# Routing of a mixture: places in slots, bf16 compares, DRAM rows by partition, sum in PSUM

**Trace summary.** The page is one execution under the profiler, slowest core; times in us unless marked ns, Lnnn a source line. Parts: engine busy times, 40 slices in busy tenths (PEclk is TensorE's granted clock), DMA queues, the critical chain, the costliest instruction groups (busy, mean ns, idle before and its releaser), DMA issues. The chain is left out here.

```text
span 927.2 us, 16522 instructions
## 1 busy us (share of the span) xinstructions
PE 745.1 (80%) x6055; PEld 492.4 (53%) x6055; DVE 671.2 (72%) x1189; ACT 380.1 (41%) x678; POOL 382.1 (41%) x551
## 2 busy tenths in 40 slices
PE   0578987899989997678964977599999998985593
PEld 0356457788869985356533634244444443553362
DVE  7889878999877798889631348789999995361232
ACT  3223750112126602122701524078888888360251
POOL 3444016887871320445063536233333333107253
PEclk9989999999999999989976989589999999998697
DMA  3000000000000001400111123664000000011113
GB/s 84 0 1 1 1 0 1 2 1 1 1 1 2 1 1 28 143 1 1 37 49 25 42 71 110 172 118 77 10 10 9 10 10 10 7 47 51 18 41 114
DMA packets 33397, 30.28 MB, mean 33 GB/s; under 512 B 6599, under 2 KB 27655, under 8 KB 33319
## 3 DMA queue, kind: packets, MB, share of 16 engines
q1 hardware_dynamic: 29678, 22.37, 9.6%
q0 software_dynamic: 2944, 6.04, 2.7%
q10 hardware_dynamic: 696, 0.82, 0.4%
HBM read 16.89 MB, written 10.35 MB: 29 GB/s over the span
## 5 line engine op out<-in xcount | busy, mean ns | idle before, releaser
L2243 DVE TENSOR_REDUCE blockmax<-c_bank 128x8 f32<-128x1024 f32 x144 | 173.2, 1220 | 21.2 <-PE c_bank L2374 17.1
L2304 ACT ACTIVATE PT<-c_bank 128x1024 f32<-128x1024 f32 x144 | 146.9, 1027 | 36.7 <-PE c_bank L2396 34.4
L2410 PE MATMUL c_bank<-PT,V 128*9 128x256 f32 (+1 forms) x1408 | 86.9, 344 | 3.7 <-ACT OT L2296 2.6
L2367 PE MATMUL c_bank<-KA,QA 48*128 48x128 bf16 (+3 forms) x608 | 60.6, 284 | 24.1 <-DMA KA<-PT 8.8
L2193 POOL TENSOR_SCALAR_AFFINE_SELECT PT<-PT 128x256 f32<-128x256 f32 x128 | 49.3, 408 | 69.8 <-ACT PT L2304 69.4
L1007 PE MATMUL sums<-prod,ident 128*128 128x128 f32 x512 | 66.5, 285 | 9.5 <-DVE prod L1080 8.9
L1007 PEld LDWEIGHTS sums<-prod,ident 128*128 128x128 f32 x512 | 61.1, 196 | 17.0 <-DVE prod L1080 13.4
L1551 POOL DMA_INDIRECT routed_results<-results_m,target_m x46 | 44.8, 973 | 58.5 <-DVE results_m L1809 54.9
L400 PE MATMUL gu_f<-gu_wT,xqT_f 128*128 128x352 f32 x128 | 49.8, 536 | 13.5 <-DVE h_f L320 11.1
L2396 PE MATMUL c_bank<-QA,KA 51*128 51x128 bf16 (+3 forms) x480 | 57.1, 301 | 0.7 <-DVE blockmax L2243 0.7
L1832 DVE TENSOR_TENSOR r_h_m<-r_silu_m,m_bank_m 128x256 f32<-128x256 f32 x46 | 19.4, 421 | 51.0 <-ACT r_silu_m L1732 48.7
(11 more groups left out here) (379 smaller groups left out, 1790.3 us busy)
## 6 DMA issues: line engine op xcount, KB each, us to landing
scaled_rows<-xs_m SPq DMA_DIRECT2D x8, 256.0 KB, 2.2
back_m<-routed_results SPq DMA_DIRECT2D x8, 256.0 KB, 3.6
qk_parts_dram<-PT SPq DMA_DIRECT2D x8, 256.0 KB, 2.7
qk_parts_dram<-PT SPq DMA_DIRECT2D x4, 384.0 KB, 3.5
QA<-qk_parts_dram SPq DMA_DIRECT2D x6, 256.0 KB, 4.6
KA<-qk_parts_dram SPq DMA_DIRECT2D x6, 256.0 KB, 6.4
m_gu<-in_rt_gate SPq DMA_DIRECT2D x1, 1024.0 KB, 5.8
m_gu<-in_rt_up SPq DMA_DIRECT2D x1, 1024.0 KB, 8.3
```

Source lines behind the costliest of these rows:

```text
L2243: nc.vector.tensor_reduce(blockmax[:, h % 2, :, HALFQ * n:HALFQ * (n + 1)], slot_of((1, m)).rearrange("p b (n c) -> p b n c", c=P), AX.X, ...
L2304: nc.scalar.activation(PT[:, u % PRING, :, :], slot_of((0, u)), ACT.Exp, scale=SCALE).then_inc(s_pt, 1)
L2367: ins = nc.tensor.matmul(out[:, b, n * P:end * P], QA[at, h, PLACE[i] * P:(PLACE[i] + 1) * P], KA[at, h, spot * P:(spot + end - n) * P], s ...
L2410: ins = nc.tensor.matmul(O[32 * g:32 * g + DH + 1, f * P:f * P + n], V[:, b, j, h, :], PT[:, u % PRING, b, o:o + n], start=(a % len(VALUES ...
```

**Old kernel.**

| | us |
|---|---|
| median of 3 runs | 931.83 (927.16 to 932.23) |
| profiled execution | 928.89 |
| its span | 927.2 |
| busy PE / DVE / ACT / POOL | 745.1 / 671.2 / 380.1 / 382.1 |
| scaled_rows<-xs_m, 256 KB, issue to landing (median) | 2.2 |
| back_m<-routed_results, 256 KB, issue to landing (median) | 3.6 |

**Task.**

```python
x = x + 0.5 * ffn0(layernorm(x));  x = x + attn0(layernorm(x));  x = x + 0.5 * ffn0(layernorm(x))
x = x + 0.5 * moe(layernorm(x));   x = x + attn1(layernorm(x));  x = x + 0.5 * moe(layernorm(x))

def moe(hidden):                       # 8 experts, inner size 256
    logits = x @ gate_w
    top_id, score = argmax(logits), sigmoid(max(logits))
    xs = x * score
    g, u = xs @ rt_gate[e], xs @ rt_up[e]          # for every expert e
    y = (silu(g) * u) @ rt_down[e]
    routed = y of the expert top_id                 # one expert for each token
    shared = (silu(x @ sh_gate) * (x @ sh_up)) @ sh_down
    return shared + routed
```

**Patch.** The places are counted in units of one slot (1/128 for a row), so that the slot comes from one rounding and the number of slots of an expert from one addition. The factors for slots and lanes become bf16 arrays with the tile as the innermost index, compared with full-size constants, and the second factor moves from GpSimd to VectorE. A token's DRAM row is partition * 16 + tile instead of tile * 128 + partition, so each partition's rows of a group are contiguous. The factor 0.5 moves to the copy of each result. In the first mixture the residual and the returned rows are added in PSUM by identity matmuls, VectorE measures there, and ScalarE copies the sum to the residual.

```diff
 # constants (GpSimd, one time, in the stage before)
-        nc.gpsimd.memset(self.ones[:, :], 1.0)
+        nc.gpsimd.memset(self.ones[:, :], UNIT)
+        for t, base, step in ((self.slots, 0, 1), (self.lanes, -255, 4)):
+            ins = nc.gpsimd.iota(t[:, :, :], pattern=[[step, t.shape[1]], [0, TILES]], base=base, channel_multiplier=0, ...)
+        nc.gpsimd.tensor_scalar(self.lanes[:, :, :], self.lanes[:, :, :], 1.0 / 512.0, None, ALU.mult)
...
-    return dram.rearrange("(t p) c -> p t c", p=P)
+    return dram.rearrange("(p t) c -> p t c", t=TILES)
...
-        in_slot = f("in_slot", [P, TILES, SLOTS])
-        number = f("number", [P, TILES, 2, SLOTS], BF16)
-        in_lane = f("in_lane", [P, TILES, P], BF16)
+        in_slot = f("in_slot", [P, SLOTS, TILES], BF16)
+        number = f("number", [P, 2, SLOTS, TILES], BF16)
+        in_lane = f("in_lane", [P, P, TILES], BF16)
...
 # GpSimd
-                pool.wait_ge(s_slot, 1)
-                nc.gpsimd.tensor_tensor(number[:, :, 1, :], in_slot[:, :, :], wide(moe.full[:, :], [P, TILES, SLOTS]), ALU.mult
-                                        ).then_inc(s_number, 1)
...
 # TensorE
-                        pe.wait_ge(s_lane, t // GROUP + 1)
-                        ins = nc.tensor.matmul(numbers, in_lane[:, t, :], number[:, t].rearrange("p a s -> p (a s)"),
+                        pe.wait_ge(s_lane, t // (TILES // 2) + 1)
+                        ins = nc.tensor.matmul(numbers, in_lane[:, :, t], number[:, :, :, t].rearrange("p a s -> p (a s)"),
...
                 if out is None:
+                    pe.wait_ge(s_h, SLOTS)
+                    pe.wait_ge(s_hT, SLOTS)
+                    for g in range(4):
+                        nc.tensor.matmul(bank[:, g, :], k.ident[:, :], group_of_x(g), start=True, stop=False, skip_group_check=True)
+                    pe.wait_ge(s_res, SLOTS)
                     pe.wait_ge(s_stored, 16 * SLOTS)
-                    keep_busy(k, gu[:, 0, :], 5)
+                    keep_busy(k, bank[:, 4, :], 3)
+                    for g in range(4):
+                        pe.wait_ge(s_back[g], 16)
+                        nc.tensor.matmul(bank[:, g, :], k.ident[:, :], back[:, 4 * g:4 * g + 4, :]...,
+                                         start=False, stop=True, skip_group_check=True).then_inc(s_added, 1)
...
 # ScalarE
-                nc.scalar.activation(number[:, :, 0, :], in_slot[:, :, :], ACT.Identity, scale=moe.next[:, 0:1]).then_inc(s_number, 1)
+                nc.scalar.activation(number[:, 0], in_slot[:, :, :], ACT.Identity, scale=moe.row[:, 0:1]).then_inc(s_number, 1)
...
+                if out is None:
+                    for g in range(4):
+                        act.wait_ge(s_measured, g + 1)
+                        nc.scalar.copy(group_of_x(g), bank[:, g, :])
...
 # VectorE
-                    ch.link(nc.vector.tensor_tensor(more[:, :, :], wide(upto[:, :, TILES - 1], ET),
-                                                    moe.full[:, :].unsqueeze(1).to_broadcast(ET), ALU.is_gt))
-                    ch.link(nc.vector.tensor_reduce(needed[:, :], more[:, :, :], AX.X, ALU.add))
-                    ch.link(nc.vector.tensor_tensor_scan(ends[:, :], moe.ones[:, 0:EXPERTS], needed[:, :], 0.0, ALU.mult, ALU.add))
-                    ch.link(nc.vector.tensor_tensor(begins[:, :], ends[:, :], needed[:, :], ALU.subtract))
+                    ch.mark(nc.vector.tensor_scalar(needed[:, :], upto[:, :, TILES - 1], BELOW_HALF, TO_WHOLE, ALU.add, ALU.add))
+                    ch.link(nc.vector.tensor_tensor_scan(ends, needed[:, :], moe.to_whole[:, :], 0.0, ALU.add, ALU.add))
...
-                    ch.link(nc.vector.tensor_copy(whole[:, :], spot[:, :]))
-                    ch.link(nc.vector.tensor_scalar(whole[:, :], whole[:, :], -P, None, ALU.bitwise_and))
-                    ch.link(nc.vector.tensor_copy(high[:, :], whole[:, :]))
+                    ch.link(nc.vector.tensor_scalar(high[:, :], spot[:, :], TO_WHOLE, -TO_WHOLE, ALU.add, ALU.add))
+                    nc.vector.tensor_tensor(in_slot[:, :, :], moe.slots[:, :, :], high[:, :].unsqueeze(1).to_broadcast([P, SLOTS, TILES]),
+                                            ALU.is_equal).then_inc(s_slot, 1)
                     ch.link(nc.vector.tensor_tensor(low[:, :], spot[:, :], high[:, :], ALU.subtract))
...
-                    for t in range(TILES):
-                        ins = nc.vector.tensor_scalar(in_lane[:, t, :], moe.lane[:, :], low[:, t:t + 1], None, ALU.is_equal)
+                    nc.vector.tensor_tensor(number[:, 1], in_slot[:, :, :], moe.ordinal[:, :].unsqueeze(1).to_broadcast([P, SLOTS, TILES]),
+                                            ALU.mult).then_inc(s_number, 1)
+                    for g in range(2):
+                        at = slice(g * TILES // 2, (g + 1) * TILES // 2)
+                        nc.vector.tensor_tensor(in_lane[:, :, at], moe.lanes[:, :, at], low[:, at].unsqueeze(1).to_broadcast(
+                            [P, P, TILES // 2]), ALU.is_equal).then_inc(s_lane, 1)
...
-                    nc.vector.tensor_copy(results[:, j, :], y[:, j % 2, 0:D]).then_inc(s_res, 1)
+                    nc.vector.tensor_scalar(results[:, j, :], y[:, j % 2, 0:D], 0.5, None, ALU.mult).then_inc(s_res, 1)
...
                 for g in range(4):
-                    dve.wait_ge(s_back[g], 16)
-                    nc.vector.scalar_tensor_tensor(xr, back[:, 4 * g:4 * g + 4, :]..., 0.5, xr, ALU.mult, ALU.add).then_inc(s_added, 1)
                     if out is None:
                         dve.wait_ge(s_added, g + 1)
-                        k.tile_stats(4 * g, 4)
+                        for t in range(4 * g, 4 * g + 4):
+                            ins = nc.vector.bn_stats(k.stats[:, t, :], bank[:, g, (t % 4) * D:(t % 4 + 1) * D])
+                        ins.then_inc(s_measured, 1)
+                    else:
+                        dve.wait_ge(s_back[g], 16)
+                        nc.vector.tensor_tensor(group_of_x(g), group_of_x(g), back[:, 4 * g:4 * g + 4, :]..., ALU.add).then_inc(s_added, 1)
```

More of the change, by code:

```diff
@@ L1415 @@
 HALVES = INNER // P
+UNIT = 1.0 / P
+BELOW_HALF = 255.0 / 512.0
+TO_WHOLE = 1.5 * 2.0 ** 23
 class Moe:
@@ L1430, in __init__ @@
         self.falling = k.sb("m_falling", [P, EXPERTS], ctx=ctx)
-        self.full = k.sb("m_full", [P, TILES], ctx=ctx)
+        self.to_whole = k.sb("m_to_whole", [P, EXPERTS], ctx=ctx)
+        self.bounds = k.sb("m_bounds", [P, EXPERTS + 1], ctx=ctx)
         self.slot = k.sb("m_slot", [P, SLOTS], ctx=ctx)
-        self.edge = k.sb("m_edge", [P, SLOTS], ctx=ctx)
-        self.lane = k.sb("m_lane", [P, P], BF16, ctx=ctx)
+        self.slots = k.sb("m_slots", [P, SLOTS, TILES], BF16, ctx=ctx)
+        self.lanes = k.sb("m_lanes", [P, P, TILES], BF16, ctx=ctx)
         self.spare = k.sb("m_spare", [P, SLOTS], ctx=ctx)
-        self.next = k.sb("m_next", [P, 1], ctx=ctx)
+        self.row = k.sb("m_row", [P, 1], ctx=ctx)
+        self.ordinal = k.sb("m_ordinal", [P, TILES], BF16, ctx=ctx)
         self.s_w, self.s_c = k.sem("s_mw"), k.sem("s_mc")
@@ L1453, in on_gpsimd @@
         nc = k.nc
-        nc.gpsimd.memset(self.ones[:, :], 1.0)
+        nc.gpsimd.memset(self.ones[:, :], UNIT)
+        nc.gpsimd.memset(self.to_whole[:, :], -TO_WHOLE)
+        nc.gpsimd.memset(self.bounds[:, :], 0.0)
         nc.gpsimd.memset(self.not_yet[:, :], 0.0).then_inc(self.s_c, 1)
@@ L1457, in on_gpsimd, with by_partition @@
         pool.wait_ge(self.s_c, 2)
-        nc.gpsimd.affine_select(out=self.not_yet[:, :], in_=self.not_yet[:, :], compare_op=ALU.is_gt, fill=-1.0,
+        nc.gpsimd.affine_select(out=self.not_yet[:, :], in_=self.not_yet[:, :], compare_op=ALU.is_gt, fill=-UNIT,
                                 base=0, pattern=[[1, P]], channel_multiplier=-1)
         nc.gpsimd.memset(self.going[:, :, 0:1].rearrange("p e t -> p (e t)"), 0.0)
-        for t, base, step, by_partition in ((self.falling, EXPERTS, -1, 0), (self.full, 0, P, 0), (self.slot, 0, 1, 0), (self.edge, 0, P, 0),
-                                            (self.lane, 0, 1, 0), (self.spare, TOKENS + 1, P, 1), (self.next, 1, 1, 1)):
+        for t, base, step in ((self.slots, 0, 1), (self.lanes, -255, 4)):
+            ins = nc.gpsimd.iota(t[:, :, :], pattern=[[step, t.shape[1]], [0, TILES]], base=base, channel_multiplier=0,
+                                 allow_small_or_imprecise_dtypes=True)
+        ins.then_inc(self.s_c, 1)
+        pool.wait_ge(self.s_c, 3)
+        nc.gpsimd.tensor_scalar(self.lanes[:, :, :], self.lanes[:, :, :], 1.0 / 512.0, None, ALU.mult)
+        for t, base, step, by_partition in ((self.falling, EXPERTS, -1, 0), (self.slot, 0, 1, 0), (self.spare, TOKENS + 1, P, 1), (self.row, 0, 1, TILES), (self.ordinal, 1, 1, 0)):
             nc.gpsimd.iota(t[:, :], pattern=[[step, t.shape[1]]], base=base, channel_multiplier=by_partition,
                            allow_small_or_imprecise_dtypes=True)
-def tiled(dram):
```

(68 more changed lines are left out.)

**After the run.** Slower: a run takes 0.56% more time than it did.

The changed kernel takes 933.22 us (median of 35 runs, 928.59 to 939.71), the kernel before 929.23 us in the same number of runs. The ratio is 1.0056, with a 95% interval of 1.004 to 1.0072: slower by 5.2 us (3.7 to 6.7). The forecast was 926.6 us, faster.

A forecast was written before the change was run, and what follows sets the result against it. The prediction took the gathers to set each mixture's pace, their start hanging on the routing chain, not TensorE. Gains of 2.6 + 1.6 + 1.0 = 5.2 us gave 926.6 us, range 918 to 932.

The forecast's parts named there:

- the larger constants on GpSimd: GpSimd's bigger constant arrays: said to lie ahead of its first wait and cost nothing.
- The start of the gathers: Routing chain before the gathers in each mixture: number matmuls end near 464.6, not 466.15; 1.3 us counted per mixture.
- the compares: Routing on VectorE: sixteen lane compares of 3.29 us become two large bf16 ones, about 1.2 us together, at worst 2.4.
- ScalarE's factor: Scaled slots in the routing: stay at 462.88 plus 0.61, so the number matmuls begin only near 463.5.
- the sixteen number matmuls: TensorE matmuls before the source rows are known: 0.07 us each, from near 463.5 to near 464.6.
- The end of the first mixture: Adding and measuring returned rows: with the sum in PSUM, ends near 555.4 instead of 557.0, saving 1.6 us.
- The end of the second mixture: Return transfers in longer pieces: should save about 1 us at the end of the second mixture.
- earlier gathers carry over one to one into the end: Each mixture: the gathers set the pace, so any shift of their start reappears in full at the end.
- The named way to be slower: VectorE's standstill behind the gathers stops inside the slot loop: some 6 us lost per mixture, about 939 us; slower overall 0.14.

**Why the prediction was wrong.**

**The main cause.** The changed kernel took 933.22 us beside 929.23, slower by 5.2 us (3.7 to 6.7), where 5.2 us of gain were forecast. The prediction said that the larger constants on GpSimd lie ahead of GpSimd's first wait and cost nothing. That step failed, and with it the direction. GpSimd had nothing else to do there, but VectorE had: it applied the layer norm, and its one-input operations stood still while GpSimd counted and scaled 128 x 2048 numbers, for 2.46 and 5.40 us. One application of 128 x 128 took 5.50 us, and from the first application to the next step there were 10.68 us in place of 4.11: 6.57 us lost on the path of the whole layer, which waits for this normalisation. With only these two GpSimd operations added to the kernel before, it took 934.41 us beside 928.23 (ratio 1.009, interval 1.0059 to 1.0121). With the changed kernel's lane constants spread by ScalarE instead, in 1.91 us and beside an undisturbed VectorE, it took 925.2 us (ratio 0.9961, interval 0.9936 to 0.9986). So the constants account for the slowdown, and the rest of the change is a gain.

The Trainium skill, page "SBUF — State Buffer", section "Who interferes with whom", states that VectorE in a two-port mode and GpSimd share a pair of ports and that the second to issue is blocked for the whole of the first's operation. The trace agrees that VectorE was blocked: 5.50 us of VectorE beside 5.40 us of GpSimd, with the ends 0.08 us apart; the profile does not name the mode that an operation ran in. By the same section of the Trainium skill an operation with two SBUF inputs contends with a GpSimd operation that reads SBUF. The trace agrees that the two contend, but there GpSimd gave way: with such an operation in the layer norm GpSimd's scaling took 7.37 us, and VectorE's sixteen took 4.29 us with no stall.

**The start of the gathers, forecast 1.3 us earlier in each mixture.** The order of the waits was right and the size too large: from the top logits to the source rows the path went from 11.05 to 10.10 us, 0.95 less. It was right that the compares gain 2 us (3.29 to 1.29) and that ScalarE's factor, which begins 7.50 us after the top logits in both kernels, then holds the matmuls back. The term mis-sized is the sixteen number matmuls: taken at 0.07 us each, 1.1 us, they took 1.68 us together, 0.105 each. (The prediction's own times, 466.15 and 464.6, differ by 1.55 us; it counted 1.3 and gave no reason.) Both factors are now read with the tile innermost, so neighbouring columns lie 32 bytes apart, and the profile has a median of 148 ns for a weight load in place of 96 and 275 ns for a matmul in place of 182. The granted clock was 1.00 in both stretches, so it is not the cause. That the stride is the cause was not tried.

**The end of the first mixture, forecast 1.6 us shorter.** From the issue of the return transfers to the last operation it went from 8.96 to 8.39 us, 0.57 less. The forecast end, 555.4, lies 7.4 us after the issue at 548.03. Less the measured 0.58 for the last copy, four measurements of 0.87 and a matmul of 0.86, it left about 2.4 us (an estimate) for the transfers. The first matmul that needs one began 3.08 us after the issue, where the first addition had begun after 2.86, and the measuring began 1.16 us after that matmul. So the step that failed is the start of the first sum: transfers and first matmul together took about 0.9 of the missing microsecond.

**The end of the second mixture, forecast 1.0 us shorter.** Longer pieces did not make the transfers faster: the median from issue to landing was 3.6 us before and 3.7 after, while the number of packets in the whole execution fell from 33397 to 27253. From issue to the first addition it was 2.74 us before and 3.09 after, and from issue to the end of the execution 10.1 and 10.2. This term came out as zero.

**The sum as it came out.** Twice 0.95 and 0.57 are 2.5 us gained, not 5.2. With 6.6 us lost at the constants the balance is 4.1 us slower, inside the measured 3.7 to 6.7. Without the loss the change gained 3.6 us (1.3 to 5.9), and the 2.5 lies in this interval. The forecast was also counted from 931.83 us, the median of three runs; from 929.23 the same sum gives 924.0. In the two profiled executions the whole mixtures became shorter by 1.6 and 4.5 us. Most of the 4.5 lies between the last gather and the return transfers (54.1 us before, 50.4 after), and the unchanged mixtures took 48.4 and 48.3 us there in the execution with the two GpSimd operations added, so it is not shown to be a gain of the change. For the same reason it stays open whether earlier gathers carry over one to one into the end, as the prediction assumed.

**The named way to be slower.** The prediction's strongest rival was that the standstill behind the gathers falls inside the slot loop. A second piece of it did appear there, 15.12 us on VectorE, but without the loss of some 6 us that was forecast for it. The routed part started 4.69 us after the last gather, and in the unchanged mixtures 8.8 us in one execution (496.17 to 504.95) and 4.8 in another, with the two GpSimd operations added (501.58 to 506.37). It had a smaller price: from the first routed hidden row to the return transfers the first mixture took 45.5 us, in the kernel before 43.1, and the granted clock was 0.50 in the first 6 us, where the kernel before had 1.00. From the last gather to the return transfers that makes 50.2 us, between the 51.9 of the kernel before and the 48.4 of the same mixture with the two GpSimd operations added.

**What to carry to other kernels.**

An idle engine is not free time as long as its work can hold up a neighbour: before putting constants on GpSimd, look at what VectorE does in the same microseconds, and give broadcast fills to ScalarE, as was tried here, or to a stretch in which VectorE waits, which was not. When a change lengthens a stage that it seems not to touch, look there for one instruction whose duration equals that of another engine's. A faster factor is worth only what the slower of the two leaves over, and a new layout may be paid for where another engine reads it.

**What the runs showed of the hardware that was not expected.**

- GpSimd's scaling of 128 x 2048 bf16 took 5.40 us, while ScalarE spread and scaled the same 128 x 2048 from 128 numbers in 1.91 us.
- In the operations tried here, which engine gave way went with VectorE's operation: with one input VectorE stood still (5.50 us for one that normally takes 0.34), with two inputs GpSimd became slower (5.40 to 7.37 us) and VectorE did not wait, even where its operation began 3.39 us after GpSimd's. The order in which the two begin was not varied by itself.
- The standstill behind the gathers (ScalarE and VectorE wait while GpSimd issues them) takes both forms in the changed mixture. In one piece, in the execution with the constants on ScalarE, TensorE worked from 495.65 us on, before the slot loop began at 501.26, and the granted clock in the loop's first 10 us was 1.00. In two pieces, TensorE was idle for 10.22 us before the loop; the granted clock was then 0.50, its lower level of 1.2 GHz, for 6 us, and 0.96, mostly the level of 2.4 GHz, in the next 4. From the first routed hidden row to the return transfers the first took 43.3 us, the second 45.5. The windows, first the changed kernel, then the one with the constants on ScalarE (stretch, length, busy time of TensorE's matmuls, TensorE's weight loads, VectorE, ScalarE and GpSimd, granted clock, DMA share and GB/s):

```profile
506.00:509.00 3.00, 2.50 (x6) 1.35 (x7) 0.87 (x3) 0.67 (x3) 0.00 (x0) 0.50 0.00 0
509.00:512.00 3.00, 3.00 (x10) 1.85 (x10) 0.62 (x2) 0.92 (x3) 0.00 (x0) 0.50 0.02 5
512.00:516.00 4.00, 4.00 (x24) 2.84 (x23) 1.13 (x4) 2.08 (x7) 1.98 (x2) 0.96 0.06 18
```

```profile
501.00:511.00 10.00, 9.96 (x51) 6.12 (x50) 3.33 (x10) 5.11 (x17) 2.95 (x3) 1.00 0.07 22
```

What releases ScalarE and VectorE in that standstill stays open: the profile shows no semaphore for it, and no run here was made for it.
